# The softmax shift made by one reduction and the result stored four tiles at a time, in an attention and mixture-of-experts kernel

### Which function is being tuned?

```python
def _L0_attn_ref(x, ...):                    # 8 heads of 64, keys and values from a latent of 64
    q = (x @ Wq.T).reshape(b, t, N_HEADS, HEAD_DIM)
    kv_latent = x @ Wkv_down.T
    k = (kv_latent @ Wk_up.T).reshape(b, t, N_HEADS, HEAD_DIM)
    v = (kv_latent @ Wv_up.T).reshape(b, t, N_HEADS, HEAD_DIM)
    scores = jnp.einsum('bqhd,bkhd->bhqk', q, k) * scale
    attn = jax.nn.softmax(scores, axis=-1)
    out = jnp.einsum('bhqk,bkhd->bqhd', attn, v)
    return out.reshape(b, t, N_HEADS * HEAD_DIM) @ Wo.T

x = L0_attn_x
x = x + 0.5 * _L0_ffn_ref(_layernorm(x, axis=-1), ...)
x = x + _L0_attn_ref(_layernorm(x, axis=-1), ...)
x = x + 0.5 * _L0_ffn_ref(_layernorm(x, axis=-1), ...)
```

### Which lines change?

`dve_shift` makes the maxima with one `tensor_reduce` over the two halves instead of a `tensor_tensor` and a `tensor_scalar`, with one wait less; the buffer `shift_q` goes. ScalarE's copy out of PSUM has `scale=-1.0`. The store loop becomes 11 written-out stores: seven of four tiles (512 KB) and four of one tile (128 KB), each after the last tile it holds.

```diff
--- before.py
+++ after.py
@@ -56,6 +56,7 @@
 MAXES = QT * 2
 LOADS = 4
 LAG = 3
+STORE = 4
 RING = 4
 ROW_PAIRS = QT // 2
 QUERY_BLOCKS = (3, 4)
@@ -119,7 +120,6 @@
         small_i = sb("small_i", [P, EXPERTS], I32)
         maxes = sb("maxes", [P, MAXES * 2])
         top_q = sb("top_q", [P, 2 * QT])
-        shift_q = sb("shift_q", [P, 2 * QT])
         shift_t = sb("shift_t", [QT, 2, P], F32R)
 
 
@@ -731,22 +731,20 @@
             dve.wait_ge(sem("max_taken"), n)
             cols = slice(c * QT, (c + 1) * QT)
             halves = maxes[:, c * MAXES:(c + 1) * MAXES].rearrange("p (q h a) -> p a q h", h=2, a=2)
-            nc.vector.tensor_tensor(top_q[:, cols].rearrange("p (a q) -> p a q", a=2), halves[:, :, :, 0],
-                                    halves[:, :, :, 1], ALU.max).then_inc(sem("shift_top"), 1)
-            dve.wait_ge(sem("shift_top"), u + 1)
             if not isinstance(u, int) or u > 0:
                 dve.wait_ge(sem("shift_turned"), u)
-            nc.vector.tensor_scalar(shift_q[:, cols].bitcast(F32R), top_q[:, cols], -1.0, None, ALU.mult) \
+            nc.vector.tensor_reduce(top_q[:, cols].rearrange("p (a q) -> p a q", a=2), halves, AX_X, ALU.max) \
                 .then_inc(sem("shift_made"), 1)
 
         def pe_shift(pe, u, c):
             pe.wait_ge(sem("shift_made"), u + 1)
-            nc.tensor.transpose(ps_x[0:QT, 0:P], shift_q[:, c * QT:(c + 1) * QT], ident[:, :]) \
+            nc.tensor.transpose(ps_x[0:QT, 0:P], top_q[:, c * QT:(c + 1) * QT], ident[:, :]) \
                 .then_inc(sem("shift_turned"), 1)
 
         def act_shift(act, u, c):
             act.wait_ge(sem("shift_turned"), u + 1)
-            nc.scalar.activation(shift_t[:, c, :], ps_x[0:QT, 0:P], ACT.Copy).then_inc(sem("shift_copied"), 1)
+            nc.scalar.activation(shift_t[:, c, :], ps_x[0:QT, 0:P], ACT.Copy, scale=-1.0) \
+                .then_inc(sem("shift_copied"), 1)
 
         def sp_shift(sp, u, c):
 
@@ -1364,12 +1362,13 @@
             sp_scaled_rows(sp, "f1")
             sp_attention(sp)
             sp_scaled_rows(sp, "f2")
-            with sp.Fori(0, NT) as t:
-                col = sp.snap(t * D)
-                sp.wait_ge(sem("ffn_added_f2"), t + 1)
-                sp.dma_start(out_tiles[:, ds(t, 1), :], x_res[:, ds(col, D)].unsqueeze(1)) \
+            stores = [(t, STORE) for t in range(0, NT - STORE, STORE)] + [(t, 1) for t in range(NT - STORE, NT)]
+            for t, n in stores:
+                sp.wait_ge(sem("ffn_added_f2"), t + n)
+                sp.dma_start(out_tiles[:, t:t + n, :],
+                             x_res[:, t * D:(t + n) * D].rearrange("p (t d) -> p t d", d=D)) \
                     .then_inc(sem("out_stored"), 16)
-            sp.wait_ge(sem("out_stored"), 16 * NT)
+            sp.wait_ge(sem("out_stored"), 16 * len(stores))
 
         @block.gpsimd
         def _(pool):
```

### What does the profiler show before the change?

The page is one execution under the profiler, slowest core; times in us unless marked ns, Lnnn a source line. Parts: engine busy times, 40 slices in busy tenths (PEclk is TensorE's granted clock), DMA queues, the critical chain, the costliest instruction groups (busy, mean ns, idle before and its releaser), DMA issues.

```text
span 1228.3 us, 17831 instructions
## 1 busy us (share of the span) xinstructions
PE 1016.4 (83%) x5480; PEld 586.1 (48%) x5481; DVE 792.7 (65%) x1211; ACT 488.4 (40%) x760; POOL 676.9 (55%) x385
## 2 busy tenths in 40 slices
PE   5839975499999989999998999998999999559800
PEld 4828842244444554444454444445455555538600
DVE  6565457657878746787873777877667744565431
ACT  1354431244444344444434444442445554344300
POOL 0025344277777627677644777773687785035371
PEclk9999956599999989999998999999999999669955
DMA  8055522000000100000010000001001000145453
GB/s 287 7 168 156 148 71 88 24 2 1 1 1 1 44 2 1 1 1 1 1 44 2 1 1 1 1 1 43 1 1 76 30 1 1 34 154 161 133 151 121
DMA packets 39484, 60.26 MB, mean 49 GB/s; under 512 B 5872, under 2 KB 33008, under 8 KB 38384
## 3 DMA queue, kind: packets, MB, share of 16 engines
q1 hardware_dynamic: 19424, 25.30, 5.8%
q0 software_dynamic: 6912, 18.88, 5.8%
q10 hardware_dynamic: 13072, 15.09, 3.5%
HBM read 30.81 MB, written 23.07 MB: 44 GB/s over the span
## 4 chain that ended last, share of the span: by engine, by line
PE 60%; DVE 11%; issue 9%; ACT 8%; POOL 7%; DMA 3%; ACTq 0%; DVEq 0%; POOLq 0%; SPq 0%
PE ps_o L928 14%; PE ps L913 9%; PE ps L560 6%; PE ps L720 5%; ACT arena_b L1120 5%; POOL arena_b L1322 5%; PE ps_x L700 4%; DVE maxes L726 3%; PE ps L916 3%; PE ps L1061 3%; PE ps L197 2%; PE ps_x L949 2%; ACT rows_store L476 2%; POOL arena_b L675 2%; PE ps L544 1%
## 5 line engine op out<-in xcount | busy, mean ns | idle before, releaser
L1322 POOL TENSOR_TENSOR arena_b<-arena_b 128x1024 f32<-128x1024 f32 x224 | 537.1, 2398 | 275.4 <-PE ps_o L928 168.7
L726 DVE TENSOR_REDUCE maxes<-ps 128x2 f32<-128x1024 f32 x256 | 311.7, 1218 | 184.0 <-PE ps L720 181.0
L1120 ACT ACTIVATE arena_b<-ps 128x1024 f32<-128x1024 f32 x256 | 255.8, 1024 | 190.7 <-PE ps L916 178.3
L928 PE MATMUL ps_o<-arena_b,latent_now 128*64 128x512 f32 x1024 | 261.6, 618 | 14.2 <-ACT arena_b L1120 5.3
L913 PE MATMUL ps<-q_split,keys_now 64*128 64x512 f32 x1536 | 223.5, 396 | 0.0
L509 POOL DMA_INDIRECT arena_b<-scaled_x,token_of x80 | 75.8, 947 | 178.5 <-issue 83.1
L913 PEld LDWEIGHTS ps<-q_split,keys_now 64*128 64x128 f32 x1536 | 147.1, 188 | 30.3 <-issue 2.4
L928 PEld LDWEIGHTS ps_o<-arena_b,latent_now 128*64 128x64 f32 x1024 | 53.1, 135 | 150.2 <-ACT arena_b L1120 132.9
L1239 DVE RECIPROCAL rows_store<-rows_store 128x256 f32<-128x256 f32 (+1 forms) x72 | 112.6, 1565 | 12.0 <-ACT rows_store L1131 12.0
L916 PE MATMUL ps<-q_shift 64*128 64x512 f32 x512 | 101.9, 393 | 0.0
L675 POOL DMA_INDIRECT arena_b<-sorted_y,slots x64 | 60.8, 950 | 67.2 <-DVE x_res L683 27.9
(11 more groups left out here) (175 smaller groups left out, 1127.1 us busy)
## 6 DMA issues: line engine op xcount, KB each, us to landing
sorted_y<-arena_b ACTq DMA_DIRECT2D x80, 128.0 KB
scaled_x<-rows_store SPq DMA_DIRECT2D x32, 256.0 KB, 2.1
x_res<-x_in SPq DMA_DIRECT2D x4, 1024.0 KB, 13.0
keys_now<-keys_next SPq DMA_DIRECT2D x4, 1024.0 KB, 4.6
out<-x_res SPq DMA_DIRECT2D x32, 128.0 KB
arena_a<-w_gu SPq DMA_DIRECT2D x1, 2048.0 KB, 16.0
arena_a<-w_gu ACTq DMA_DIRECT2D x1, 2048.0 KB, 7.7
arena_b<-scaled_x,token_of POOLq DMA_INDIRECT x80
```

The source lines that it names most:

```text
L726: nc.vector.tensor_reduce(maxes[:, 2 * m:2 * m + 2], ps[2][:, :, :], AX_X, ALU.max) \
L928: last = nc.tensor.matmul(ps_o[h, :], latent_now[:, kt, :], src, start=(kt == 0), stop=(kt == KT - 1))
L1120: nc.scalar.activation(dst, ps_s[n % 2][:, :, :], ACT.Exp, scale=SCALE).then_inc(sem("exp_done"), 1)
L1322: nc.gpsimd.tensor_tensor(t, t, probs[kt % PROBS].rearrange("p a n -> p (a n)"), ALU.add) \
```

### What were the times without the change?

| what | before |
|---|---|
| time, median of 3 runs (lowest to highest) | 1227.82 us (1227.70 to 1228.21) |
| the profiled execution: its own time / its span | 1230.1 us / 1228.3 us |
| TensorE matmul busy | 1016.4 us, 83% |
| VectorE busy | 792.7 us, 65% |
| ScalarE busy | 488.4 us, 40% |
| GpSimd busy | 676.9 us, 55% |
| share of the chain that ended last: TensorE, VectorE, issue, ScalarE, GpSimd, DMA | 60%, 11%, 9%, 8%, 7%, 3% |

### Faster or slower?

Change in run time: -1.8%.

| | before | after |
|---|---|---|
| time, median of 4 runs each | 1228.01 us (1227.70 to 1230.95) | 1207.02 us (1206.53 to 1209.13) |
| ratio, with its 95% interval | | 0.982 (0.980 to 0.984) |
| span of the profiled execution | 1228.3 us | 1204.9 us |
| VectorE busy | 792.7 us | 718.3 us |
| TensorE matmul busy | 1016.4 us | 1012.0 us |

The account below looks back on a forecast made before the run. The prediction took TensorE to bound the attention and the stores to bound the end. It summed 1227.8 - 15 (end) - 2 (attention) = 1211 us, range 1206 to 1222.

Parts of the forecast that it names:

- The pair of small operations gives back some 65 us of VectorE: Attention, shift on VectorE: one reduction replaces two operations costing 31.9 + 43.3 us, for some 65 us less VectorE time.
- They were slow because they waited for something that GpSimd holds, and a reduction does not wait: Attention, shift: operations over 1 us each likely wait for GpSimd; a reduction, if it escapes that, takes about 0.2 us.
- Of this, 2 us lie on the path: Attention, bound by TensorE: little of the saved VectorE time shortens the kernel; 2 us counted.
- The stores are bound by a cost of each transfer, about 1.1 us: Kernel's end: each 128 KB store costs about 1.1 us; 512 KB blocks take about 4.2 us, so no backlog forms.
- The end is 17 us shorter, less 1 to 3 for contention: Stores at the kernel's end: last lands at about 1211 us, saving 17 us, less 1 to 3 us contention with gathers.
- The sum: Whole kernel: 1227.8 - 15 - 2 = 1211 us, from the store and attention terms.
- The way to a slower time: Stores cost by 1 KB rows, and the reduction waits longer for GpSimd: about 1231 us; chance of slower 0.03.

### Why was the prediction right and where it was wrong?

**The main cause.** The kernel is 21.0 us faster (1228.0 to 1207.0 us, ratio 0.982). About 15.5 us come from the end (15.3 in the trace, 15.7 by the run with this part alone). SyncE's loop of 32 stores had six register, branch and transfer instructions for each store, and while GpSimd gathered they came to last 0.7 us each by the trace's records (the five beside the transfer take 0.03 to 0.06 us in a quiet stretch); 20 stores were left when the last tile was ready, and the end came 20.7 us after it. With the stores written out it comes 5.4 us after. The number that shows the cause: with the loop written out and nothing else changed, 32 stores of 128 KB as before, the kernel took 0.9878 of its old time (15.0 us less), and with blocks of four tiles written out 0.9872 (15.7 us less). The other way round, with the 32 stores written out and seven register and branch instructions put behind each, the kernel took 1.0063 of its old time (7.7 us more). Why these instructions slow down is not shown, nor whether they would in an execution that is not profiled, as every one timed here was. The rest, 8 to 10 us, comes from the shift, whose two operations waited for GpSimd on VectorE; with it alone changed the ratio was 0.9921 (9.7 us less). The two parts alone sum to 25.4 us, above the 21.0 of both, which the intervals allow.

**The pair of small operations gives back some 65 us of VectorE.** Right: 75.2 us became 5.1.

**They were slow because they waited for something that GpSimd holds, and a reduction does not wait.** Right. An operation with two inputs in SBUF (8 columns, 1029 ns in the mean) and a scalar operation in fp32 (1396 ns) waited: each of the 36 instances that started during one of GpSimd's additions, which take 2.4 us, ended 27 to 32 ns after that addition. Reductions of the same columns took 165 ns beside the same additions, and two of them in a row 325 ns. By the Trainium skill, "GPSIMD Engine Reference", section "Key points", GpSimd shares its SBUF interfaces with VectorE, and contends with VectorE instructions that have two SBUF inputs or run in a 2-port performance mode. The trace agrees for the two inputs, with the 1029 ns beside 165 and the ends tied to those of the additions; that the scalar operation was in such a mode is no row's to show.

**Of this, 2 us lie on the path.** This step failed, and its term was mis-sized: it measured 9.5 us (825.5 to 816.0 us from the first exponential to the second routing, and 816.4 with the shift alone changed). I had read the matmuls on the keys of the present batch, which waited 2.1 us for VectorE, and left out those on the next batch's keys, the same line of the kernel with 14.2 us of such waiting in the same stretch. That wait fell to 9.7 us, a gain of 4.5 us; nearly all of it is the 1.4 us at the fourth pair of three batches. I also left out the clock. In the changed kernel TensorE was at 1.2 GHz for 6.8 us at the starts of the later batches and not for 17.0, and 4.1 us were gained there. Not all of this is the shift's. A kernel with the attention of before and other stores had 10.2 us at 1.2 GHz, and its attention took 823.1 us, 2.4 less than before. Beside one with reductions for the shift that also had 10.2 us (817.0 us), this gives 6.1 us for the shift at a like clock; the other 3.4 of the 9.5 us go with the clock and with what varies from one execution to the next, and were not separated.

**The stores are bound by a cost of each transfer, about 1.1 us.** This step failed, though the time that it gave was nearly right. The mean of 1.1 us over the 21 stores from 1204.1 us on mixed two things: the 5.6 us of the iteration in which the gathers ended, and 0.89 us for each of the later ones, which is the loop's instructions in sequence. Single stores that are written out are issued in 0.33 us each and follow the tiles, beside the same gathers; so the 3.2 us that each of the first 11 stores took is not contention with the gathers for the transfer either. The comparison with a transfer of 256 KB that lands in 2.1 us said nothing against this: it told how long a transfer takes, not what the queue does between two.

**The end is 17 us shorter, less 1 to 3 for contention.** Right in size: 15.3 us in the trace from the last add to the end, 15.7 with the store alone. The path was another: I had the last store end the kernel 3.4 us after the last add. All stores had landed 1.7 us after it, and the kernel ended 5.4 us after it, 0.2 us behind the end of a DRAIN on GpSimd. This DRAIN ends 8.82 us after the end of the last gather's issue, before and after; before, the stores outlasted it by 14 us. The last tile came 2.6 us later after the second routing than before. 1.3 us of this lies between the issue of the last gather and its add (2.9 us before, 4.2 after; 3.9 with the store alone, 3.7 with the shift alone), the rest in the expert stage, whose length varied from 99.9 to 101.3 us over all traces. No run ties either to the blocks of the store. The 1.3 us behind the last gather cost nothing, as GpSimd's DRAIN ends later still.

**The sum.** 16.8 us forecast and 21.0 measured: the end was right within a microsecond or two for a wrong reason, which is luck, and the attention gave 7.5 us more than its term, of which the later last tile took back 2.6. The way to a slower time, stores priced by their 1 KB rows, has nothing for it here: blocks of 512 KB were issued in 0.37 us and kept pace.

### What carries over to other kernels?

Before a queue's pace is put down to its transfers, look at what the queue executes between two of them: compare the durations of its register and branch instructions in a quiet stretch and in a busy one, and try the same transfers written out. When those transfers are out of the way, look for what ends the kernel next: here a DRAIN of GpSimd, behind which faster stores show nothing. A small VectorE operation of over a microsecond may be one that waits: compare its end with the ends of GpSimd's, and try a form that others in the same stretch show at its bare cost. And when a waiting engine is TensorE, add up all groups of the line, each buffer's by itself, and look at the granted clock behind each wait, since a stretch at half clock may go with it; then compare traces with like clocks, as such stretches also vary between executions of the same code.

### What did the runs show of the hardware that was not expected?

By their records, SyncE's instructions slowed to 0.70 us each while GpSimd issued gathers, whatever they were: register operations, moves, branches and stores. In the six traces that have it, the first such instruction comes 8 to 17 us after the first of these gathers, latest with 16 stores in the body, and the last ends 0.4 to 2.1 us after the last add. With only one SyncE instruction for each store it did not show in the trace at all.

SyncE is not alone in it. Of before, VectorE's register instructions in its loop of additions keep 0.07 us through the stretch. With the shift alone changed, the last of them slow down as well:

```profile
L683 DVEq FUSED_REGOPS  x32: 13/69/700, 1161.6 to 1202.9; - x32
```

From 1195.9 us on, VectorE's and SyncE's records take turns there, 0.70 us apart, and the last additions come 1.40 us apart, where the gathers are 1.25 us apart:

```profile
1200.16 0.43 DVE L683 SCALAR_TENSOR_TENSOR x_res<-arena_b,x_res 128x256 f32 x1 [0.97 <-issue]
1201.56 0.42 DVE L683 SCALAR_TENSOR_TENSOR x_res<-arena_b,x_res 128x256 f32 x1 [0.97 <-issue]
```

The kernel with eight blocks of stores in a loop shows the same.

The records also come late in this stretch. The register instruction that stands ahead of the last addition in VectorE's program is recorded at 1202.9 us, and the addition starts at 1201.56. And of before, the DMA queue that carries the stores, between 1193.8 and 1195.7 us:

```profile
q1 hardware_dynamic: 144, 0.13, 19.9%
```

These are all 144 packets of one store, and its issue is on record at 1195.73 us, after them. So 0.70 us is the distance at which records come, and not shown to be the time that an instruction takes to execute. The delay itself is real in these executions: the packets of three successive stores start at 1187.6, 1193.9 and 1202.8 us. But every execution timed here has a span and a granted clock of its own on record, so all were profiled, and whether the recording slows the queues was not tested.

By the Trainium skill, "Runtime: NRT & Kernel Launch", section "Instruction fetch mechanics", a taken branch to a target outside the two pages held makes the queue fetch it and stall. The runs here speak against this as the cause: the 0.7 us also showed in a body of 16 stores with no branch in it, and the queue of kind "instruction" moved 2 packets from 1160 us on, before and with the stores written out alike. What paces the records, and what the gathers have to do with it, stays open; no run took the gathers away.
